# Image rows in 16 KB bands and patches in neighbour pairs: a vision-transformer layer on one core

**Trace summary.** One profiled execution on the slowest core, in us unless ns is written; L12 is line 12 of the kernel. 1 busy time (PEld: TensorE's weight loads), 2 busy tenths in 40 slices (PEclk: granted clock), 3 DMA queues, 4 the chain that ended last, 5 costly groups with the idle time before them and its releaser, 6 DMA issues.

```text
span 252.2 us, 4999 instructions
## 1 busy us (share of the span) xinstructions
PE 238.5 (95%) x1567; PEld 166.4 (66%) x1567; DVE 184.7 (73%) x539; ACT 141.0 (56%) x263; POOL 81.7 (32%) x98
## 2 busy tenths in 40 slices
PE   3989999999999879999999999999999999999993
PEld 3977999999998858554654654655655655655540
DVE  2669889999867687878678778778778778756122
ACT  2052246777677434666666665665765765764730
POOL 8124676766744242123113113213213203200000
PEclk9999999999999979999999999999999999999999
DMA  7994225400000000001000000000000000000101
GB/s 147 239 192 146 83 86 184 194 4 0 3 0 3 0 3 1 1 0 23 22 0 21 21 0 21 21 0 21 21 0 21 21 0 21 21 0 21 25 16 26
DMA packets 18959, 10.25 MB, mean 41 GB/s; under 512 B 11950, under 2 KB 17710, under 8 KB 18816
## 3 DMA queue, kind: packets, MB, share of 16 engines
q1 hardware_dynamic: 16704, 8.88, 14.1%
q10 hardware_dynamic: 2112, 1.05, 2.0%
q0 software_dynamic: 128, 0.13, 0.3%
HBM read 5.86 MB, written 4.19 MB: 40 GB/s over the span
## 4 chain that ended last, share of the span: by engine, by line
PE 89%; DVE 4%; ACT 2%; issue 1%; DMA 1%; POOL 1%; DVEq 0%
PE ps L1030 24%; PE ps L1022 14%; PE ps L1023 12%; PE ps L894 8%; PE ps L845 4%; PE ps L944 3%; PE ps L996 3%; PE ps L1042 3%; PE ps L958 3%; PE ps L890 2%; PE ps L875 2%; PE ps L1036 2%; PE ps L989 1%; PE ps L884 1%; PE ps L864 1%; PE ps L932 1%
## 5 line engine op out<-in xcount | busy, mean ns | idle before, releaser
L503 ACT ACTIVATE pt<-ps 128x1024 f32<-128x1024 f32 x64 | 64.3, 1024 | 49.4 <-PE ps L1023 48.6
L1030 PE MATMUL ps<-pt,w_sb 128*64 128x512 f32 x256 | 61.8, 604 | 0.0
L1022 PE MATMUL ps<-xhl,w_hh 128*128 128x512 f32 x124 | 52.4, 423 | 0.3 <-ACT pt L503 0.3
L1023 PE MATMUL ps<-xm,w_aug 82*128 82x512 f32 x124 | 49.4, 399 | 0.0
L366 POOL TENSOR_TENSOR rstd<-var,minus_half 128x4 f32<-128x4 f32 x16 | 16.1, 1007 | 102.0 <-DVE var L738 102.0
L1022 PEld LDWEIGHTS ps<-xhl,w_hh 128*128 128x128 f32 x124 | 23.5, 189 | 17.9 <-ACT pt L503 12.6
L1030 PEld LDWEIGHTS ps<-pt,w_sb 128*64 128x64 f32 x256 | 15.6, 136 | 28.4 <-issue 23.6
L1023 PEld LDWEIGHTS ps<-xm,w_aug 82*128 82x128 f32 x124 | 23.5, 190 | 4.5
L894 PE MATMUL ps<-w_bd,x_pt 128*128 128x128 f32 x192 | 25.3, 275 | 0.0
L894 PEld LDWEIGHTS ps<-w_bd,x_pt 128*128 128x128 f32 x192 | 24.6, 192 | 0.7
L845 PE MATMUL ps<-ident 128*128 128x128 f32 x147 | 20.8, 303 | 3.9 <-DMA ident<-const_ident_dram 3.9
(11 more groups left out here) (117 smaller groups left out, 397.8 us busy)
## 6 DMA issues: line engine op xcount, KB each, us to landing
residual_by_patch<-h_sb SPq DMA_DIRECT2D x8, 256.0 KB, 2.0
h<-residual_by_patch SPq DMA_DIRECT2D x1, 2048.0 KB, 8.3
out_dram<-xc SPq DMA_DIRECT2D x16, 128.0 KB, 2.0
x_sb<-in_x_dram ACTq DMA_DIRECT2D x4, 256.0 KB, 7.3
x_sb<-in_x_dram SPq DMA_DIRECT2D x4, 256.0 KB, 8.6
w_raw<-in_L_ffn_W_dram SPq DMA_DIRECT2D x2, 256.0 KB
posb<-in_L_tok_pos_embed_dram SPq DMA_DIRECT2D x1, 256.0 KB, 10.1
aug_raw<-in_L_ffn_W_dram SPq DMA_DIRECT2D x1, 256.0 KB
```

What stands on the lines that cost most here:

```text
L503: nc.scalar.activation(hid[:, pair], ps[:, at:at + 2, :], ACT.Gelu).then_inc(hid_ready, 1)
L1022: nc.tensor.matmul(ps[:, bank, :], w1_hh[:, e, :], xhl[p][:], start=True, stop=False)
L1023: mm = nc.tensor.matmul(ps[:, bank, :], w_aug[:, e * HID:(e + 1) * HID], xm[p][:], start=False, stop=True)
L1030: mm = nc.tensor.matmul(ps[k * E:(k + 1) * E, B_DOWN, :], w2_sb[:, 2 * pair + k, :], hid[:, pair, k, :], start=False, stop=(pair == 3), sk ...
```

**Old kernel.**

| | before |
|---|---|
| time, three runs | 254.13 us median (251.66 to 254.25) |
| the profiled execution's own time | 254.04 us |
| span of that execution in the profile | 252.2 us |
| TensorE busy | 238.5 us (95%) |
| VectorE, ScalarE, GpSimd busy | 184.7, 141.0, 81.7 us |
| TensorE's share of the chain that ended last | 89% |
| mean granted clock of TensorE | 0.993 |
| DMA packets | 18,959, of which 11,950 under 512 B |

**Reference program.**

```python
patches = x[:, 0].reshape(B, 16, 8, 64, 8).transpose(0, 1, 3, 2, 4).reshape(B, 1024, 64)
h = einsum('bnk,ek->bne', patches, tok_W) + tok_b + pos_embed       # (8, 1024, 64)
h = h + attention(layernorm(h))      # 8 heads, softmax of q over the features, of k over the 8 x 8 features of a patch
h = h + experts(layernorm(h))        # top 2 of 8, 64 -> 128 -> 64 with gelu
```

**Change tried.** A partition now takes the eight image rows of one patch row (16 KB in one piece of DRAM, loaded in two pieces of four rows) instead of 8 rows of 128 columns. Image 0 to 3 and 4 to 7 lie in the two halves of the partitions. VectorE regroups the left half of the patches and ScalarE the right half, each in two copies of all 128 partitions. A patch transpose takes two neighbouring patches, so even patches come to lie in partitions 0 to 63 of `pt` and odd ones in 64 to 127. An embedding block is 16 products of 64 x 64 instead of 4 of 128 x 128. The token order within a block is then even patches first, and each residual store, the residual load, the position load and each output store becomes two transfers of 64 partitions.

```diff
-        x_sb = sb("x_sb", [P, 2, PATCH, 32, PATCH])
-        x_pt = sb("x_pt", [P, 32, 2, PATCH, PATCH])
-        pt = sb("pt", [P, 4, NH, P])
+        x_sb = sb("x_sb", [P, PATCH, 64, PATCH])
+        x_pt = sb("x_pt", [P, 64, PATCH, PATCH])
+        pt = sb("pt", [P, P, 32])
...
-        def load_x(eng, fh):
-            images = x.rearrange("(q b) o (m p) c -> q (b o m) p c", q=2, p=PATCH)
-            for part in range(2):
-                for q in range(2):
-                    at = fh * 256 + part * 128
-                    eng.dma_start(x_sb[fh * 64:(fh + 1) * 64, q, :, part * 16:(part + 1) * 16, :]
-                                  .rearrange("m p f w -> m p (f w)"),
-                                  images[q, :, :, at:at + 128]).then_inc(ld_x[part][2 * fh + q], 16)
+        EVEN_ODD = (slice(0, E), slice(E, P))
+        def load_x(eng, half):
+            images = x.rearrange("r o (m p) c -> (r o m) p c", p=PATCH)
+            at = EVEN_ODD[half]
+            for rows in range(2):
+                k = slice(4 * rows, 4 * rows + 4)
+                eng.dma_start(x_sb[at, k].rearrange("m p f w -> m (p f w)"),
+                              images[at, k, :].rearrange("m p c -> m (p c)")).then_inc(ld_x[rows], 16)
...
-        def regroup_x(eng, copy, part, fh, q):
-            at, f = slice(fh * 64, (fh + 1) * 64), slice(part * 16, (part + 1) * 16)
-            eng.wait_ge(ld_x[part][2 * fh + q], 16)
-            copy(x_pt[at, f, q].rearrange("m f p w -> m p f w"), x_sb[at, q, :, f]).then_inc(x_ready[part], 1)
+        def regroup_x(eng, copy, half):
+            f = slice(32 * half, 32 * half + 32)
+            for rows in range(2):
+                k = slice(4 * rows, 4 * rows + 4)
+                eng.wait_ge(ld_x[rows], 32)
+                copy(x_pt[:, f, k].rearrange("m f p w -> m p f w"), x_sb[:, k, f]).then_inc(x_ready[half], 1)
...
+            regroup_x(act, lambda dst, src: nc.scalar.activation(dst, src, ACT.Copy), 1)
...
-            for part in range(2):
-                for q in range(2):
-                    for fh in (1, 0):
-                        regroup_x(dve, nc.vector.tensor_copy, part, fh, q)
+            regroup_x(dve, nc.vector.tensor_copy, 0)
...
-                sp.dma_start(res_rows[g], h_sb[:, g, :]).then_inc(res_out, 16)
+                for odd, at in enumerate(EVEN_ODD):
+                    sp.dma_start(res_rows[odd, g], h_sb[at, g, :]).then_inc(res_out, 16)
...
-                    sp.dma_start(out_v[j, :, GT * half:GT * (half + 1), :],
-                                 o_sb[:, 2 * j + half, :].rearrange("a (r e) -> a r e", r=GT)).then_inc(stored[half], 16)
+                    for odd, at in enumerate(EVEN_ODD):
+                        sp.dma_start(out_v[odd, j, :, GT * half:GT * (half + 1), :],
+                                     o_sb[at, 2 * j + half, :].rearrange("a (r e) -> a r e", r=GT))\
+                            .then_inc(stored[half], 16)
...
-                                             x_pt[:, 4 * t + f].rearrange("m q p w -> m (q p w)"), ident[:])
+                                             x_pt[:, 8 * t + 2 * f:8 * t + 2 * f + 2].rearrange("m f p w -> m (f p w)"), ident[:])
...
-                for b in range(4):
-                    mm = nc.tensor.matmul(ps[:, B_EMB, :].rearrange("c (q b e) -> c b q e", q=2, b=4)[:, b],
-                                          pt[:, b, g, :], w_bd[:, 0, :], start=True, stop=True)
+                for r in range(R):
+                    for at in EVEN_ODD:
+                        mm = nc.tensor.matmul(ps[at, B_EMB, r * E:(r + 1) * E],
+                                              pt[at, 16 * r + 2 * g:16 * r + 2 * g + 2].rearrange("k m j -> k (m j)"),
+                                              w_bd[at, 0, at], start=True, stop=True)
```

More of the change, by code:

```diff
@@ L118, in bass_vit_layer_kernel @@
         xc = sb("xc", [P, NH, ROW])
-        sq = x_sb[:].rearrange("p q k f w -> p (q k f w)").rearrange("p (g f) -> p g f", g=NH)
+        sq = x_sb[:].rearrange("p k f w -> p (k f w)").rearrange("p (g f) -> p g f", g=NH)
         s1 = sb("s1", [P, NH, R])
@@ L127, in bass_vit_layer_kernel @@
         xn = xc
-        xnt = x_pt[:].rearrange("p f q k w -> p (f q k w)").rearrange("p (g b c) -> p g b c", g=NH, b=4)
+        xnt = x_pt[:].rearrange("p f k w -> p (f k w)").rearrange("p (g b c) -> p g b c", g=NH, b=4)
         kmax_h = sb("kmax_h", [P, 2, E])
@@ L163, in bass_vit_layer_kernel @@
         mask = sb("mask", [P, 2, GT, 32])
-        hid = pt[:].rearrange("k b g c -> k (b g c)").rearrange("k (n a c) -> k n a c", n=4, a=2)
+        hid = pt[:].rearrange("k c j -> k (c j)").rearrange("k (n a c) -> k n a c", n=4, a=2)
         aug_minus = sb("aug_minus", [KM, NX * HID])[:]
@@ L173, in bass_vit_layer_kernel @@
         ld_ident, ld_w, ld_bias = sem("ld_ident"), sem("ld_w"), sem("ld_bias")
-        ld_x = [[sem(f"ld_x{part}_{n}") for n in range(4)] for part in range(2)]
+        ld_x = [sem("ld_x_upper"), sem("ld_x_lower")]
         x_ready = [sem("x_ready_left"), sem("x_ready_right")]
@@ L230, in tiles_ps @@
             return ps[odd * E:(odd + 1) * E, B_T, 0:2 * P].rearrange("k (t c) -> k t c", t=2)
-        def load_x(eng, fh):
-            images = x.rearrange("(q b) o (m p) c -> q (b o m) p c", q=2, p=PATCH)
-            for part in range(2):
-                for q in range(2):
-                    at = fh * 256 + part * 128
-                    eng.dma_start(x_sb[fh * 64:(fh + 1) * 64, q, :, part * 16:(part + 1) * 16, :]
-                                  .rearrange("m p f w -> m p (f w)"),
-                                  images[q, :, :, at:at + 128]).then_inc(ld_x[part][2 * fh + q], 16)
-        def regroup_x(eng, copy, part, fh, q):
-            at, f = slice(fh * 64, (fh + 1) * 64), slice(part * 16, (part + 1) * 16)
-            eng.wait_ge(ld_x[part][2 * fh + q], 16)
-            copy(x_pt[at, f, q].rearrange("m f p w -> m p f w"), x_sb[at, q, :, f]).then_inc(x_ready[part], 1)
+        EVEN_ODD = (slice(0, E), slice(E, P))
[12 more added lines that the diff above has]
+                copy(x_pt[:, f, k].rearrange("m f p w -> m p f w"), x_sb[:, k, f]).then_inc(x_ready[half], 1)
         def patches_out(t):
-            return (pt[:].rearrange("k b g (m a f) -> k (b g m) a f", m=2, a=2)[:, :, :, 4 * t:4 * t + 4],
-                    ps[:, t, :].rearrange("k (f a c) -> k c a f", f=4, a=2))
+            return (pt[:, :, 4 * t:4 * t + 4], ps[:, t, :].rearrange("k (j c) -> k c j", j=4))
         @block.sync
@@ L259, in _ @@
             sp.dma_start(tokb_sb[:], tok_b.partition_broadcast(P)).then_inc(ld_bias, 16)
-            sp.dma_start(posb[:], pos[0].rearrange("(g c) e -> c g e", g=NH)).then_inc(ld_bias, 16)
+            for odd, at in enumerate(EVEN_ODD):
+                sp.dma_start(posb[at], pos[0].rearrange("(g k f) e -> f k g e", g=NH, f=2)[odd]).then_inc(ld_bias, 16)
             sp.wait_ge(zeroed, 2)
@@ L282, in _ @@
             sp.dma_start(prio[:], c_prio).then_inc(ld_ffn, 16)
-            res_rows = h_dram.rearrange("(g c) f -> g c f", g=NH)
+            res_rows = h_dram.rearrange("(g k f) e -> f g k e", g=NH, f=2)
             with sp.Fori(0, NH) as g:
                 sp.wait_ge(h_ready, g + 1)
-                sp.dma_start(res_rows[g], h_sb[:, g, :]).then_inc(res_out, 16)
[L289 to L293, removed]
+                for odd, at in enumerate(EVEN_ODD):
+                    sp.dma_start(res_rows[odd, g], h_sb[at, g, :]).then_inc(res_out, 16)
+            sp.wait_ge(res_out, 32 * NH)
+            for odd, at in enumerate(EVEN_ODD):
+                sp.dma_start(h2[at].rearrange("a j r e -> a (j r e)"),
+                             h_dram.rearrange("(k f j) e -> f k (j e)", f=2, j=8)[odd]).then_inc(res_in, 16)
+            out_v = out.rearrange("r (k f j) e -> f j k r e", f=2, j=8)
             with sp.Fori(0, NG // 2) as j:
@@ L296, in _ @@
                     sp.wait_ge(out_ready, 2 * j + half + 1)
-                    sp.dma_start(out_v[j, :, GT * half:GT * (half + 1), :],
-                                 o_sb[:, 2 * j + half, :].rearrange("a (r e) -> a r e", r=GT)).then_inc(stored[half], 16)
+                    for odd, at in enumerate(EVEN_ODD):
+                        sp.dma_start(out_v[odd, j, :, GT * half:GT * (half + 1), :],
+                                     o_sb[at, 2 * j + half, :].rearrange("a (r e) -> a r e", r=GT))\
+                            .then_inc(stored[half], 16)
             for half in range(2):
-                sp.wait_ge(stored[half], 16 * (NG // 2))
+                sp.wait_ge(stored[half], 32 * (NG // 2))
         @block.gpsimd
@@ L319, in _ @@
             pool.wait_ge(zeroed, 10)
-            pool.wait_ge(ld_bias, 16 * 2)
+            pool.wait_ge(ld_bias, 16 * 3)
             nc.gpsimd.tensor_tensor(posb[:], posb[:], tokb_sb[:].unsqueeze(1).to_broadcast([P, NH, E]),
@@ L797, in group @@
                     variance2(u + 3, 1 - p)
-            dve.wait_ge(res_in, 16)
```

(3 more changed lines are left out.)

**Forecast.** The prediction took the start to be bound by warm-up transposes, not the image load; 254.1 + 0.9 (embedding) + 0.4 (last store) + 0.5 (identity) = 255.9 us, 8 times in 10 between 253.4 and 259.0.

**Effect.** Slower: a run takes 2.3% more time than it did.

The changed kernel takes 258.91 us (median of 4 runs, 258.0 to 260.2) against 254.0 us for the kernel before: a ratio of 1.0229, 95% interval 1.0191 to 1.0267. The two medians lie 4.9 us apart; the ratio is formed from the single runs and not from these medians, and stands for 5.8. The kernel became slower by more than the noise, by about 5 us. The profiled execution (258.19 us) has a span of 256.4 us against 252.2, which is 4.2 us more, and these can be placed.

What follows compares the result with a forecast made beforehand.

Steps and rivals of the forecast that it cites:

- an identity 3 us late: At the start, the larger opposite risk: the identity load waits behind pieces of x, comes 3 us late and gives 258.5 us.
- x at 10 to 11 us, so the load comes out even: At the start: x lands then, one regrouping copy per half follows, ready at about 12 us, so nothing is added.
- The new load needs all 2 MB before any half is whole: At the x load: neither half of the patches is complete until the whole 2 MB has landed.
- The start is bound by the warm-up and not by the load: At the start: 50 warm-up transposes run until 12.4 us and patch transposes follow at once, so earlier x buys nothing.
- The embedding blocks, 0.9 us more: On the chain: five embedding blocks go from 8 to 32 matmul records, each 0.19 us longer, about 0.9 us.
- The last store as two issues: At the end: the last output store becomes two issues, about 0.4 us more; its 2.0 us to land stays.
- The identity delayed by x, 0.5 us: At the start: the identity, loaded beside x in small pieces, can fall behind pieces of 8 KB; 0.5 us added.

**Why the prediction missed the size.**

The prediction was slower by 1.8 us, 255.9, in a range up to 259.0. The direction was right, though it gave more to "within 1%" (0.56) than to "slower by over 1%" (0.38). The measured step, 4.9 us by the medians, is nearly three times the forecast one. That 258.91 us lies within the range is luck: the only way up there that it named, to 258.5 us, was an identity 3 us late, and that did not happen.

**The step that failed: "x at 10 to 11 us, so the load comes out even".** In the changed kernel the last of x landed at 13.66 us. TensorE had ended its 50 warm-up transposes at 12.04 and was idle for 2.4 us, and the first embedding block moved from 17.14 to 19.35 us. This is the main cause of the outcome: the first patch transpose now needs all 2 MB of x, and these come in transfers of 64 partitions, which are slow (13.66 us to the last landing, against 10.2 over 128 partitions). The step had two sources, and neither fits. It took the rate of another 2 MB transfer, the reload of the residual, which landed in 8.3 us; but that one goes over all 128 partitions. And it took 8.6 us for the landing of the last x pieces of the kernel before, which is the median of four; the slowest took 10.2 us and landed at about 13.4. So the new load was hardly slower than the old one, but the old one had been hidden, as only its left half was needed at the start.

Two runs show it. With the same 2 MB and the same pieces of 8 KB, but one transfer of 128 partitions per queue, all of x landed at 10.2 us, just as the prediction had assumed, and the kernel took 255.37 us (ratio to the kernel before 1.0096). With the small position loads held back until x was there, x still landed at 13.8 us and the time was 258.97, so these loads beside x were not the cause. Whether it is the partitions or the size of a transfer (1 MB instead of 512 KB) was not separated in full; over 64 partitions, transfers of 256 KB were not slower than those of 512 KB.

The Trainium skill, "SBUF — State Buffer", section "Door 1: The DMA port swizzle", says that DMA bandwidth depends on how many of 16 memory ports a range of partitions reaches, and that partitions 0 to 63 reach only 8; it gives 196 GB/s for 64 partitions and 328 for 128, at 1 MiB. The traces agree in direction, with figures above the page's: the core's transfers together moved 222 GB/s in the mean with halves and 400 with all 128, both from 2.9 to 7.4 us. The ports themselves are not seen in a trace, and here both halves were under way at once on two queues, so the mechanism is borrowed from the page; that the form decides is shown by the run.

**"The new load needs all 2 MB before any half is whole": right, and it matters only together with the slow load.** The kernel before could begin with the left half, ready at 11.15 us. With the left columns loaded first in the changed kernel, the patch transposes began at 10.74 us, and the time was 255.25 us (1.0072). Either remedy, the order or the wider transfers, was enough to remove the wait before the first patch transpose.

**"The start is bound by the warm-up and not by the load": right for the kernel before, and the reason why the loss is 2.2 us and not more.** It was taken over for the kernel after, where the load had become the bound.

**The embedding blocks, 0.9 us more: right in sum.** Five blocks were forecast to grow by 0.19 us. Four in the loop went from 0.89 to 1.08 us each (0.76 us), the first stayed at 1.17, and the stretch from the first embedding to the first context product grew by 0.9; the small rest is not placed.

**The last store as two issues, 0.4 us forecast: 1.2 measured.** The issue was sized by other issues. A store of one half of the partitions takes 0.62 us to issue where the old one took 0.38, and there are two in a row; landing took 2.2 us instead of 2.0.

**The identity delayed by x, 0.5 us: it did not happen in the changed kernel** (3.47 us against 3.90 before). It did happen with the wide load, at 5.3 us, and there it was hidden in part: the 50 warm-up transposes took 7.46 us in that execution and not 8.52, and the first embedding started at 17.48 against 17.14 us.

The three measured parts, 2.2, 0.9 and 1.2 us, make the 4.2 us between the two profiled spans, within rounding. That nothing else is lost in sum was tested: with the wide load, one output store per slab and the embedding in 128 x 128 products together (the output rows left out of patch order) the kernel took 253.9 us, a ratio of 1.0002 (0.9969 to 1.0036). That equality has an offset in it: in its profiled execution the first embedding came 1.5 us later than in the kernel before, behind an identity that landed at 5.88 us, and 1.1 us were regained by 102 us.

The further 0.7 us of the medians is not placed. TensorE's clock may be a part of it: the four executions of the changed kernel took 258.19 and 258.00 us at mean granted clocks of 0.991 and 0.988, and 260.20 and 259.64 us at 0.980 and 0.981. With the old store and embedding alone, and x still late, one execution shows 5.2 us of idle time, a granted clock of 0.50 behind it, and 16 transposes in 3.67 us instead of 1.96; that kernel took 258.23 us, and in this execution the loss at the start hides the 2 us that the trace shows as regained elsewhere. Two of its other executions, not traced, took 258.20 and 258.26 us at mean clocks of 0.987 and 0.986, against 0.977 in this one, so why its median stayed up is open. The Trainium skill, "TensorE: Matmul & The Clock Gate", section "Part 1: The HAM clock gate", says that an array that has gone idle is passed half the pulses of its 2.4 GHz clock; the trace of that execution agrees (0.50 granted behind the idle time). With 64 warm-up transposes instead of 50 the gap stayed and the time was 258.77 us, so how much of the median the clock is remains open.

**What to carry to other kernels.**

Before a transfer's rate is taken from another one in the same trace, compare the partitions that one transfer covers and not only the bytes and the size of the pieces: in this kernel the last of the same 2 MB landed 3.5 us later in halves of 64 partitions. A median over several transfers is not the landing of the last one (8.6 against 10.2 us here). When a load is regrouped, ask what the first consumer now has to wait for; either the order in which parts arrive or the rate must keep the start where it was. A transfer split in two at the very end was paid in full, each issue with its own length, while the same split in the middle (the residual here) cost nothing that the runs show.

**What the runs showed of the hardware.**

- With x loaded over 64 partitions, the two halves on two queues at once, the core's transfers moved 222 GB/s in the mean from 2.9 to 7.4 us; with one transfer of 128 partitions per queue, 400. All of x landed at 12.6 to 14.2 us in the six kernels with halves, at 10.2 in the two without. Splitting the 2 MB residual load the same way lengthened its landing from 8.3 to 9.9 us.
- The issue of an output store over 64 partitions took 0.62 us, that of one over 128 partitions 0.38; the issue of an x load over 64 partitions 0.58 (512 KB), over 128 partitions 0.41 (1 MB). Their patterns in DRAM differ too, and what lengthens the issue was not separated.
- A 64 KB load with pieces of 512 B landed in 1.8 to 3.1 us beside x in halves and in 4.5 and 5.1 us beside x over all partitions.
- In single executions TensorE's granted clock was 1.00 behind 2.4 and 2.9 us of idle time, and 0.50 behind 5.2 us.
- Sixteen 64 x 64 products on two diagonal quadrants took 1.08 us, four 128 x 128 products in their place 0.89.
